# Statistics of half of the next x by ScalarE, and tiles of 128 positions, in an agent-attention block

## The chip, the cores and the metric

The kernel runs on the 8 cores of one Trainium2 chip as one launch. The 32 images are shared out, four to a core, and no core talks to another. The metric is the device time in microseconds of the slowest core. Each core has TensorE (PE in the profile, its loads of the stationary side PEld), VectorE (DVE), ScalarE (ACT), GpSimd (POOL), and SyncE (SP), which here issues all DMAs.

## The reference, cut to what matters

All is float32. `gn` is a group norm over 32 groups of 8 channels, first without and then with weights.

```python
x: (32, 256, 56, 56)              # N = 56*56 = 3136 positions
h = gn(x)
q, k, v = gn(Wq @ h), gn(Wk @ h), gn(Wv @ h)
at = mean of q over cells of 8x8 positions           # 49 agents, 8 heads of 32
agent_attn = softmax(at*s @ k.T + bias1, over positions)
agent_v    = agent_attn @ v                           # 49 x 32 per head
q_attn     = softmax(q*s @ at.T + bias2, over agents)
y = q_attn @ agent_v + depthwise3x3(v) + b
out = x + gn(Wp @ y)
```

## The kernel before

An image is held in SBUF as channels on partitions, in two halves of 128 channels (HALVES), with 3136 positions along the free side. Work goes in CHUNKS = 7 chunks of CHUNK = 448 positions (8 rows). Where positions must lie on partitions (the turned v, the turned agent weights, the scores of the queries), a chunk is cut in SUBS = 4 tiles of SUB = 112 positions, TILES = 28 in all. Every engine has its own hand-written program, and semaphores with counts (class `Count`) tie them; the order on each engine is that in which the code lists the calls.

At the start the bias tables are built from factors: TensorE makes one tile of the query table per matmul (L1233), ScalarE copies it out (L659), and DMA stores it. After tile X_STATS_AFTER TensorE takes the group sums of x, and before tile NORM_X_AFTER ScalarE normalises the first half of x (L656).

Per image (`image(i, prefetch)` on each engine; prefetch is true for all but the last):
1. The projections to q and k (`conv`, L1242), each chunk copied out by ScalarE (`conv_out`, L666), measured by VectorE (`measure`, L859).
2. `turn_v` (L1263): v is transposed to positions on partitions, into VT; ScalarE copies (L685).
3. Two groups of two head pairs. `agent_scores` (L1314) gives scores of agents against 448 positions, VectorE adds the bias and takes maxima (L1065) into one of 16 slots (`unit_at`), ScalarE takes the exponential (`agent_weights`, L716), `turn_weights` (L1324) transposes tile by tile, ScalarE and VectorE copy (L726, L1084), `agent_sums` (L1338) multiplies with v.
4. A loop over chunks c, called the loop here, steps 0 to 6. For chunk c: the scaled weights T2 are turned back (`turn_query`, L1387), ScalarE copies them into P2 (L815), and `attend` (L1426) multiplies with agent_v on top of the depthwise sums (`depthwise`, L1406, or products of ScalarE at L784 and L791 summed by GpSimd at L629). For chunk c+2, `query_scores` (L1285) works in two pairs of tiles, VectorE adds the query bias (`add_query_bias`, L992), takes maxima (`query_maxima`, L1011), GpSimd subtracts them (`shift`, L603), ScalarE takes the exponential (`query_weights`, L731), VectorE sums (`query_sums`, L1111, L1112) and GpSimd scales (`scale`, L609). Then the output projection of chunk c-1 and, from step 4, the v projection of the next image.

The next image's x comes in while the loop begins. In steps 0 and 1 VectorE measures it, seven `bn_stats` of 448 columns per half of the channels (`x_stats`), and `channel_means` brings them together (L866 to L869). In step 2 TensorE sums over groups, VectorE derives scale and shift (`group_means`, `scale_and_shift`), and ScalarE normalises in step 3.

The query bias table of a chunk is loaded from DRAM (`query_bias`, L486 on SyncE) into one of two places behind the loads of v rows for the depthwise part (L509). On ScalarE the step runs: wait for an earlier output, four copies with the next exponential between the second and third, products, output (`attention_out`), copies of the projection.

## Time and profile before

| | |
|---|---|
| median of 2 runs | 887.89 us (885.32 to 890.45) |
| profiled execution | 884.43 us |
| its span on the slowest core, core 2 | 882.6 us |
| spans of the 8 cores | 873.1 to 882.6 us |
| granted TensorE clock of core 2 | 0.976 |
| busy: TensorE, VectorE, ScalarE, GpSimd | 791.6, 628.1, 470.2, 390.0 us |
| DMA moved | 144.14 MB |

The span runs from the first to the last instruction; what lies around it is 1.8 us here. TensorE's matmuls are pipelined, so its busy time is more than what it is bound by. The images begin their projections of q at about 66, 273, 482 and 686 us; the second one's loop lies from 371 to 457 us. A wait in a timeline is shown as idle time in square brackets, with what ended it.

### The profile page before, as it was taken

How to read it: one execution, taken by the hardware profiler on the slowest of the kernel's cores; microseconds unless marked ns; L12 is line 12 of the kernel's file. 1: busy time of each engine (PE TensorE's matmuls, PEld its weight loads, DVE VectorE, ACT ScalarE, POOL GpSimd, SP SyncE). 2: the span in 40 equal slices, each digit the busy share in tenths (PEclk: the TensorE clock that was granted, in tenths of full speed). 3: DMA queues.
4: the chain of work that ended last, by engine and by line, in shares of the span. 5: the costliest groups of instructions: out<-in, count | busy, mean ns of one | idle time of the engine just before them, and what ended most of it. 6: DMA issues, size and time to landing. Idle time of an engine off the chain costs nothing.

```text
span 882.6 us, 16940 instructions; the slowest of 8 cores (873.1 to 882.6 us)
## 1 busy us (share of the span) xinstructions
PE 791.6 (90%) x6544; PEld 432.4 (49%) x6544; DVE 628.1 (71%) x1505; ACT 470.2 (53%) x873; POOL 390.0 (44%) x225
## 2 busy tenths in 40 slices
PE   7699888988999999898999998888999998899991
PEld 3345446644445455644545454645445544664540
DVE  5998677598439867579627977769826887667636
ACT  5433257456537345756645535655654635656654
POOL 0542201386914600357851720258681450149870
PEclk9899999899999999999999999999999999999996
DMA  8838755574505696474532497375640678557513
GB/s 248 317 144 303 200 178 150 125 177 112 157 22 167 184 257 194 127 183 102 138 105 84 167 248 266 109 175 132 145 128 25 205 188 274 172 136 181 127 33 146
DMA packets 64992, 144.14 MB, mean 163 GB/s; under 512 B 6080, under 2 KB 55488, under 8 KB 63760
## 3 DMA queue, kind: packets, MB, share of 16 engines
q1 hardware_dynamic: 64912, 143.05, 57.1%
q8 instruction: 53, 0.87, 0.4%
q14 instruction: 27, 0.22, 0.1%
HBM read 105.54 MB, written 37.49 MB: 162 GB/s over the span
## 4 chain that ended last, share of the span: by engine, by line
PE 57%; DVE 20%; ACT 9%; POOL 4%; issue 4%; DMA 4%; SPq 0%; ACTq 0%; DVEq 0%; POOLq 0%
PE conv L1242 33%; PE sum L1406 6%; PE turn L1324 4%; DMA sb_bias<-query_bias_table 4%; ACT sb_scores L716 4%; PE turn L1387 3%; DVE sb_scores L992 2%; POOL sb_scores L609 2%; PE score L1314 2%; DVE sb_query_sums L1111 2%; DVE sb_chunk_stats_of_x L859 2%; PE conv L1338 2%; PE sum L1314 2%; PE score L1285 2%; PE sum L1426 1%
## 5 line engine op out<-in xcount | busy, mean ns | idle before, releaser
L1242 PE MATMUL conv<-sb_x_norm,sb_weights 128*128 128x448 f32 x672 | 261.5, 546 | 1.3 <-ACT sb_x_norm L656 1.3
L1242 PEld LDWEIGHTS conv<-sb_x_norm,sb_weights 128*128 128x128 f32 x672 | 127.8, 192 | 123.1 <-issue 120.0
L603 POOL TENSOR_TENSOR sb_scores<-sb_scores,sb_query_maxima 112x1568 f32<-112x1568 f32 x28 | 80.0, 2857 | 178.4 <-DVE sb_query_maxima L1004 154.3
L666 ACT COPY sb_k_then_projection<-conv 128x448 f32<-128x448 f32 x112 | 59.6, 532 | 152.4 <-PE conv L1242 152.4
L609 POOL TENSOR_TENSOR sb_scores<-sb_scores,sb_query_sums 112x1568 f32<-112x1568 f32 x28 | 80.0, 2857 | 97.0 <-DVE sb_query_sums L1112 54.1
L629 POOL TENSOR_TENSOR sb_v_by_position<-sb_v_by_position 128x440 f32<-128x440 f32 (+1 forms) x96 | 108.7, 1132 | 10.3
L1406 PE MATMUL sum<-sb_v_by_position,sb_depthwise_diagonals 128*32 128x440 f32 (+1 forms) x1056 | 105.6, 542 | 2.1 <-DMA sb_v_by_position<-v_rows 2.1
L859 DVE BATCH_NORM_STATS2 sb_chunk_stats<-sb_k_then_projection 128x6 f32<-128x448 f32 x112 | 64.9, 618 | 48.8 <-ACT sb_k_then_projection L666 48.7
L992 DVE TENSOR_TENSOR sb_scores<-score,sb_bias 112x392 f32<-112x392 f32 x112 | 57.2, 553 | 54.9 <-PE score L1285 23.4
L1242 PE MATMUL conv<-sb_scores,sb_weights 128*128 128x448 f32 x224 | 91.0, 550 | 0.0
L581 POOL TENSOR_TENSOR sb_k_then_projection<-sb_k_then_projection,sb_scores 128x896 f32<-128x896 f32 x21 | 43.7, 2087 | 94.8 <-ACT sb_k_then_projection L677 63.9
L1387 PE MATMUL turn<-sb_constants,sb_scores 112*113 112x112 f32 x448 | 59.4, 277 | 14.7 <-POOL sb_scores L609 7.1
L716 ACT ACTIVATE sb_scores<-sb_scores,sb_minus_agent_maxima 128x448 f32<-128x448 f32 (+1 forms) x80 | 64.7, 813 | 9.0 <-DVE sb_minus_agent_maxima L1074 9.0
L1324 PE MATMUL turn<-sb_constants,sb_scores 113*112 113x113 f32 x448 | 58.4, 269 | 10.8 <-ACT sb_scores L716 8.1
L1285 PE MATMUL score<-sb_agents_for_q,sb_q 64*112 64x98 f32 x896 | 59.3, 273 | 9.8 <-DVE sb_scores L992 7.2
L1285 PEld LDWEIGHTS score<-sb_agents_for_q,sb_q 64*112 64x112 f32 x896 | 49.8, 178 | 33.9 <-DVE sb_scores L992 16.2
L1387 PEld LDWEIGHTS turn<-sb_constants,sb_scores 112*113 112x113 f32 x448 | 51.3, 184 | 30.1 <-POOL sb_scores L609 13.7
L815 ACT COPY sb_scores<-turn 113x448 f32<-113x448 f32 x112 | 53.9, 530 | 21.4 <-PE turn L1387 21.4
L1242 PEld LDWEIGHTS conv<-sb_scores,sb_weights 128*128 128x128 f32 x224 | 40.6, 190 | 39.8 <-issue 38.6
L1406 PEld LDWEIGHTS sum<-sb_v_by_position,sb_depthwise_diagonals 128*32 128x32 f32 x1056 | 31.2, 110 | 57.8 <-issue 49.9
L731 ACT ACTIVATE sb_scores<-sb_scores 112x1568 f32<-112x1568 f32 x28 | 43.5, 1552 | 26.9 <-POOL sb_scores L603 26.5
L791 ACT ACTIVATE sb_v_by_position<-sb_v_padded,sb_params 128x440 f32<-128x440 f32 (+1 forms) x96 | 55.8, 661 | 0.0
(115 smaller groups left out, 1170.6 us busy)
## 6 DMA issues: line engine op xcount, KB each, us to landing
sb_v_by_position<-v_rows SPq DMA_DIRECT2D x132, 224.0 KB, 4.7
sb_bias<-query_bias_table SPq DMA_DIRECT2D x28, 686.0 KB, 7.1
sb_x_norm<-agent_bias_table SPq DMA_DIRECT2D x40, 448.0 KB, 6.6
sb_x_norm<-x SPq DMA_DIRECT2D x35, 448.0 KB, 5.2
v_rows<-sb_v_padded SPq DMA_DIRECT2D x32, 406.0 KB, 6.6
out<-sb_k_then_projection SPq DMA_DIRECT2D x28, 448.0 KB, 2.9
sb_scores<-x SPq DMA_DIRECT2D x21, 448.0 KB, 4.7
sb_bias<-agent_bias_table SPq DMA_DIRECT2D x16, 448.0 KB, 7.9
```

Of the source, the lines that this page charges most:

```text
L603: pool.tensor_tensor(t2, t2, QM[0:SUB, c % 2, :].unsqueeze(2).broadcast_to([SUB, SUBS * HEADS, AGENTS]), ALU.subtract).then_inc(q_sub.sem, 1)
L609: pool.tensor_tensor(t2, t2, QS[0:SUB, c % 2, :].unsqueeze(2).broadcast_to([SUB, SUBS * HEADS, AGENTS]), ALU.mult).then_inc(q_mul.sem, 1)
L629: pool.tensor_tensor(to, to, product, ALU.add).then_inc(dw_pool.sem, 1)
L666: act.copy(dst[:, t, c * CHUNK:(c + 1) * CHUNK], CV[(n + t) % 2][:, 0:CHUNK]).then_inc(cv_free.sem, 1)
L716: act.activation(scores, scores, ACT.Exp, bias=MINUS_MAX[:, h:h + 1], accum_out=UNIT_SUMS[:, h, p:p + 1]).then_inc(exp1.sem, 1)
L859: dve.bn_stats(stats, src).then_inc(s_stats, 1)
L992: dve.tensor_tensor(to, SC[g][0:SUB, 0:ALL_AGENTS].rearrange("p (s m a) -> p s m a", s=2, a=AGENTS), bias, ALU.add).then_inc(sc_free.sem, 1)
L1242: last = pe.matmul(CV[(n + t) % 2][:, 0:CHUNK], WT[:, j, k, t * P:(t + 1) * P], rhs(k), start=(k == 0), stop=(k == HALVES - 1))
L1285: last = pe.matmul(heads, Q[rows, t, n], agents, start=True, stop=True)
L1324: last = pe.transpose(TR[n % 2][0:SUB, 2 * SLOT * s:2 * SLOT * s + PAIR], unit_scores(k)[0:PAIR, SUB * s:SUB * (s + 1)], ident[0:PAIR, 0:P ...
L1387: last = pe.transpose(TR[n % 2][0:PAIR, SUB * s:SUB * (s + 1)], T2[0:SUB, c % 2, m:m + PAIR], ident[0:SUB, 0:SUB])
L1406: last = pe.matmul(out, DW[:, HALF_PATCHES * t + q, dx, :], rows, start=(dx == 1), stop=False, skip_group_check=True)
```

## The change

It has two parts.

Statistics: of the next x, VectorE measures only the first half of the channels, four chunks in step 0 and three in step 1. For the second half ScalarE runs, over four parts of 896, 896, 896 and 448 positions, a copy and a square, each with an accumulator output (`sums_of_x`): parts 0 and 1 in step 0, parts 2 and 3 in step 1, behind the depthwise products and ahead of the output. Each waits for the one before. A new `means_of_next_x` on VectorE brings both together.

Tiles: SUB is 128, TILES 25 (the last holds 64 positions). The tiles no longer fit the chunks, so a chunk has four or three of them: FIRST_OF_QUERIES begins chunks at tiles 0, 4, 7, 11, 14, 18, 21, and FIRST_OF_WEIGHTS at 0, 3, 7, 10, 14, 17, 21. Slots of agent scores are laid out so that the two chunks of a pair lie side by side, and P2 holds one pair of chunks (896 positions) instead of two chunks.

```diff
-SUB = 112
-SUBS = CHUNK // SUB
-TILES = N // SUB
+SUB = P
+SUBS = -(-CHUNK // SUB)
+TILES = -(-N // SUB)
+FIRST_OF_QUERIES = [(7 * c + 1) // 2 for c in range(CHUNKS)] + [TILES]
+FIRST_OF_WEIGHTS = [7 * c // 2 for c in range(CHUNKS)] + [TILES]
+WINDOW_TILES = 7
...
-X_STATS_AFTER = 4 + 2 * SUBS * FACTORS_FIRST
-NORM_X_AFTER = 2 * SUBS * 3
+X_STATS_AFTER = 4 + WINDOW_TILES * FACTORS_FIRST
+NORM_X_AFTER = WINDOW_TILES * 3
...
+X_PARTS = [slice(2 * CHUNK * k, min(2 * CHUNK * (k + 1), N)) for k in range(-(-CHUNKS // 2))]
...
+        def unit_at(g, c, e):
+            four = c // 2 - g
+            first = QUERY_TABLE if four < 0 else A_P2 + 4 * CHUNK * four if four < 3 else A_XR + 4 * CHUNK
+            return first + (e if c == CHUNKS - 1 else 2 * e + c % 2) * CHUNK
...
-                    sp.dma_start(query_slots(c), b2_dram[c]).then_inc(b2_loaded[c % 2].sem, 16)
+                    m = slice(0, len(query_tiles(c)) * ALL_AGENTS)
+                    sp.dma_start(query_slots(c)[:, m], b2_dram[c][:, m]).then_inc(b2_loaded[c % 2].sem, 16)
...
+                def sums_of_x(parts):
+                    for k in parts:
+                        for power, function in enumerate((ACT.Copy, ACT.Square)):
+                            if k == 0 and power == 0:
+                                act.wait_ge(x_loaded.sem, x_loaded.at(i + 1, CHUNKS))
+                                act.wait_ge(agv.sem, agv.at(i, GROUPS))
+                            if i or k or power:
+                                n = x_sums.at(i, 2 * k + power)
+                                act.wait_ge(x_sums.sem, n)
+                            of = X[:, 1, X_PARTS[k]]
+                            act.activation(X_SCRATCH[:, 0:of.shape[1]], of, function,
+                                           accum_out=XSUMS[:, power, k:k + 1]).then_inc(x_sums.sem, 1)
...
-                    if c >= 2:
-                        act.wait_ge(y_full.sem, y_full.at(i, c - 1))
+                    if c:
+                        act.wait_ge(y_full.sem, y_full.at(i, c - c % 2))
+                    at = SUB * FIRST_OF_QUERIES[c] % (2 * CHUNK)
...
-                        act.copy(P2[0:PAIR, c % 2, p, :], TR[n % 2][0:PAIR, 0:CHUNK]).then_inc(tr_free[n % 2].sem, 1)
+                        act.copy(P2[0:PAIR, p, at:at + width], TR[n % 2][0:PAIR, 0:width]).then_inc(tr_free[n % 2].sem, 1)
                     depthwise_products(c)
+                    if prefetch and c < 2:
+                        sums_of_x(range(2 * c, 2 * c + 2))
...
+            def means_of_next_x(i, before):
+                dve.wait_ge(s_stats, before)
+                chain(dve.bn_aggr(MV[:, 0, :], STX[:, 0, :, :].rearrange("p c s -> p (c s)")))
+                chain(dve.tensor_tensor(SQ[:, 0:1], MV[:, 0, 0:1], MV[:, 0, 0:1], ALU.mult))
+                chain(dve.tensor_tensor(MV[:, 0, 1:2], MV[:, 0, 1:2], SQ[:, 0:1], ALU.add))
+                dve.wait_ge(x_sums.sem, x_sums.at(i, 2 * len(X_PARTS)))
+                chain(dve.tensor_reduce(MV[:, 1, :], XSUMS[:, :, :], AX.X, ALU.add))
+                dve.tensor_scalar(MV[:, 1, :], MV[:, 1, :], 1 / N, None, ALU.mult).then_inc(gn_mv.sem, 1)
...
-                    if prefetch and c < HALVES:
+                    if prefetch and c < 2:
                         if c == 0:
                             dve.wait_ge(x_loaded.sem, x_loaded.at(i + 1, CHUNKS))
-                        for x_chunk in range(CHUNKS):
-                            last = x_stats(c, x_chunk)
-                        if c == HALVES - 1:
-                            channel_means(last, STX)
+                        for x_chunk in range(4 * c, min(4 * (c + 1), CHUNKS)):
+                            last = x_stats(0, x_chunk)
+                        if c == 1:
+                            means_of_next_x(i, last)
...
-                        for s in range(SUBS):
-                            last = pe.transpose(TR[n % 2][0:SUB, 2 * SLOT * s:2 * SLOT * s + PAIR],
-                                                unit_scores(k)[0:PAIR, SUB * s:SUB * (s + 1)], ident[0:PAIR, 0:PAIR])
+                        for s, u in enumerate(weight_tiles(c)):
+                            last = pe.transpose(TR[n % 2][0:rows_of(u), 2 * SLOT * s:2 * SLOT * s + PAIR],
+                                                weights_of_tile(g, c, e, u), ident[0:PAIR, 0:PAIR])
```

The other changed lines give the same loops over `query_tiles(c)` or `weight_tiles(c)` to the scores, sums, turns, copies, maxima, shifts and scales.

## Rows read from the trace of the kernel before

**Rows 1.** the chain of work that ended last, its shares by line
```profile
by line: PE conv L1242 32.5%; PE sum L1406 6.2%; issue 4.3%; PE turn L1324 3.9%; DMA sb_bias<-query_bias_table 3.7%; ACT sb_scores L716 3.6%; PE turn L1387 2.7%; DVE sb_scores L992 2.3%; POOL sb_scores L609 2.2%; PE score L1314 2.2%; DVE sb
```

**Rows 2.** busy us (instructions) of PE, PEld, DVE, ACT, POOL by stage; clock, DMA share, GB/s
```profile
core 2: us, PE busy (x) PEld busy (x) DVE busy (x) ACT busy (x) POOL busy (x), PEclk, DMA share, GB/s
...
337.00:354.00 17.00, 16.75 (x272) 10.32 (x271) 12.72 (x36) 10.38 (x26) 2.68 (x1) 0.90 0.59 188
...
354.00:371.00 17.00, 13.52 (x346) 10.77 (x346) 10.57 (x23) 12.64 (x31) 4.54 (x3) 1.00 0.43 128
...
382.50:390.30 7.80, 7.33 (x78) 3.44 (x76) 6.69 (x11) 3.35 (x6) 5.10 (x3) 1.00 0.99 250
...
424.50:457.40 32.90, 32.12 (x257) 16.50 (x257) 13.68 (x19) 19.68 (x33) 29.10 (x19) 1.00 0.46 125
...
798.00:841.00 43.00, 39.50 (x364) 21.59 (x360) 31.24 (x42) 26.38 (x46) 37.08 (x23) 1.00 0.58 139
```

**Rows 3.** the chain of two stretches: start us, us, engine, tile, line, instructions
```profile
342.49 0.49 PE conv L1338 x32
...
342.98 0.92 PE turn L1324 x8
...
425.58 0.96 PE score L1285 x16
...
426.55 0.97 PE turn L1387 x8
```

**Rows 4.** timeline of TensorE at the turns of v: start us, us, engine line
```profile
327.34 0.65 PE L1263 MATMUL turn<-sb_constants,sb_v_padded 128*112 128x128 f32 x4
327.92 1.02 PE L1314 MATMUL sum<-sb_k_then_projection,sb_agents_for_k 64*128 64x448 f32 x4
```

**Rows 5.** instructions by line and form: count, busy us, mean ns, idle before
```profile
L1387 PEld LDWEIGHTS turn<-sb_constants,sb_scores 112*113 112x113 f32 x448 | 51.3, 184 | 30.1 <-POOL sb_scores L609 13.7 <-issue 7.6 <-DVE sb_group_stats L874 6.7
...
L1324 PEld LDWEIGHTS turn<-sb_constants,sb_scores 113*112 113x112 f32 x448 | 43.4, 135 | 22.4 <-ACT sb_scores L716 19.2
...
L716 ACT ACTIVATE sb_scores<-sb_scores,sb_minus_agent_maxima 128x896 f32<-128x896 f32 x32 | 33.1, 1040 | 0.0
```

**Rows 6.** timeline of VectorE, loop steps 0 to 2 of the second image
```profile
390.34 1.04 DVE L992 TENSOR_TENSOR sb_scores<-score,sb_bias 112x392 f32<-112x392 f32 x2 [1.11 <-DMA sb_bias<-query_bias_table]
...
394.38 1.79 DVE L1011 TENSOR_REDUCE sb_query_maxima<-sb_scores 112x32 f32<-112x1568 f32 x1
...
396.68 3.77 DVE L859 BATCH_NORM_STATS2 sb_chunk_stats_of_x<-sb_x_norm 128x6 f32<-128x448 f32 x7
...
401.07 0.53 DVE L868 TENSOR_TENSOR sb_squares<-sb_channel_stats 128x2 f32<-128x2 f32 x1
...
401.71 1.15 DVE L859 BATCH_NORM_STATS2 sb_chunk_stats<-sb_k_then_projection 128x6 f32<-128x448 f32 x2
...
409.81 1.82 DVE L876 TENSOR_TENSOR sb_squares<-sb_group_stats 128x2 f32<-128x2 f32 x1
```

**Rows 7.** the chain at the load of chunk 3's query table
```profile
382.48 7.74 DMA sb_bias<-query_bias_table
```

**Rows 8.** timeline of GpSimd over the same steps
```profile
399.17 6.24 POOL L629 TENSOR_TENSOR sb_v_by_position<-sb_v_by_position 128x440 f32<-128x440 f32 x5
...
408.76 2.86 POOL L603 TENSOR_TENSOR sb_scores<-sb_scores,sb_query_maxima 112x1568 f32<-112x1568 f32 x1
```

**Rows 9.** timeline of ScalarE over the same steps
```profile
381.20 0.63 ACT L770 ACTIVATE sb_scores<-sum,sb_params 128x448 f32<-128x448 f32 x1 [2.86 <-PE sum L1426]
...
382.67 0.97 ACT L815 COPY sb_scores<-turn 113x448 f32<-113x448 f32 x2 [0.83 <-PE turn L1387]
...
390.21 2.88 ACT L791 ACTIVATE sb_v_by_position<-sb_v_padded,sb_params 128x440 f32<-128x440 f32 x5
...
397.19 0.97 ACT L815 COPY sb_scores<-turn 113x448 f32<-113x448 f32 x2 [0.95 <-PE turn L1387]
```

**Rows 10.** timeline of TensorE at its wait in loop step 2
```profile
403.85 1.03 PE L1285 MATMUL score<-sb_agents_for_q,sb_q 64*112 64x98 f32 x16 [1.09 <-DVE sb_scores L992]
```

**Rows 11.** timeline of ScalarE ahead of the first normalisation of x
```profile
34.96 0.49 ACT L659 COPY sb_bias<-turn 112x392 f32<-112x392 f32 x1 [0.17 <-PE turn L1233]
```

More of the change, by code:

```diff
@@ L70 @@
 UNITS = GROUPS * CHUNKS * IN_GROUP
-UNIT_SLOTS = 16
 UNIT_BANKS = 4
@@ L650, in _ @@
             for u in range(TILES):
-                c, s = u // SUBS, u % SUBS
+                c = [u in query_tiles(k) for k in range(CHUNKS)].index(True)
+                s = u - FIRST_OF_QUERIES[c]
                 if u == NORM_X_AFTER:
@@ L1260, in turn_v @@
                     pe.wait_ge(*turn_free(i, n))
-                    for s in range(SUBS):
-                        v = V_IN[:, t, SUB * (SUBS * u + s):SUB * (SUBS * u + s + 1)]
-                        last = pe.transpose(TR[n % 2][0:SUB, s * P:(s + 1) * P], v, ident)
+                    for s in range(min(SUBS, TILES - SUBS * u)):
+                        of = SUBS * u + s
+                        last = pe.transpose(TR[n % 2][0:rows_of(of), s * P:(s + 1) * P], V_IN[:, t, tile(of)], ident)
                     last.then_inc(tr_full.sem, 1)
@@ L1276, in query_scores @@
                         pe.wait_ge(sc_free.sem, sc_free.at(i, u))
-                        for s in range(2):
-                            n = slice(SUB * (u + s), SUB * (u + s + 1))
+                        tiles = query_tiles(c)[2 * j:2 * j + 2]
+                        for s, of in enumerate(tiles):
                             for t in range(HALVES):
@@ L1282, in query_scores @@
                                     at = s * HALF_AGENTS + t * IN_GROUP * AGENTS
-                                    heads = SC[g][0:SUB, at:at + IN_GROUP * AGENTS]
+                                    heads = SC[g][0:rows_of(of), at:at + IN_GROUP * AGENTS]
                                     agents = M2[rows, t, IN_GROUP * AGENTS * g:IN_GROUP * AGENTS * (g + 1)]
-                                    last = pe.matmul(heads, Q[rows, t, n], agents, start=True, stop=True)
-                                    if s == 1 and t == HALVES - 1:
+                                    last = pe.matmul(heads, Q[rows, t, tile(of)], agents, start=True, stop=True)
+                                    if s == len(tiles) - 1 and t == HALVES - 1:
                                         last.then_inc(sc_full.sem, 1)
@@ L1331, in agent_sums @@
                         pe.wait_ge(*turn_read(i, TR_WEIGHTS + unit(g, c, e)))
-                    for s in range(SUBS):
+                    for s, u in enumerate(weight_tiles(c)):
+                        rows = slice(0, rows_of(u))
                         for e in range(IN_GROUP):
@@ L1384, in turn_query @@
                         pe.wait_ge(*turn_free(i, n))
-                        for s in range(SUBS):
+                        for s, u in enumerate(query_tiles(c)):
+                            rows = rows_of(u)
                             m = s * HEADS * SLOT + 2 * SLOT * p
-                            last = pe.transpose(TR[n % 2][0:PAIR, SUB * s:SUB * (s + 1)],
-                                                T2[0:SUB, c % 2, m:m + PAIR], ident[0:SUB, 0:SUB])
+                            last = pe.transpose(TR[n % 2][0:PAIR, SUB * s:SUB * s + rows],
+                                                T2[0:rows, c % 2, m:m + PAIR], ident[0:rows, 0:rows])
                         last.then_inc(tr_full.sem, 1)
```

121 lines of the change are left out of this document (70 added, 51 removed).

## The prediction

> **What bounds the kernel now.** I read the chain of work that ended last first, split by line, then the busy time by stage, then the timelines of the second of the four images between 371 and 425 us. A third of the chain is the projection matmuls of line 1242, which the change leaves alone. The turns that it touches hold 3.9% (L1324) and 2.7% (L1387); the sums (L1338) and scores (L1285) stand below the last ones shown, 2.2% each at most, so 11% or 97 us in all [rows 1]. A cut of 3 in 28 instructions can't be worth more than about 10 us through TensorE. The stages differ [rows 2]: from 337 to 354 TensorE is busy 16.75 of 17.0 us; from 354 to 371 only 13.52, in turn with ScalarE; from 424.5 to 457.4, 32.12 of 32.9. Between them VectorE is the bound: the chain runs through it from the landing of a bias table at 390.3 to about 424, and in the last image GpSimd is busy 37.08 of 43.0 us.
>
> **Fewer, wider tiles on TensorE.** Now eight turns of weights take 0.92 us (0.115 each, 113 columns streaming, 112 held), 32 records of sums 0.49, 16 of scores 0.96, eight query turns 0.97 (0.121; 112 streaming, 113 held) [rows 3]. A turn of v, with 128 streaming, starts four in 0.58 us, 0.145 each [rows 4]. After the change an image has 25 tiles, not 28.
> - Turns of weights and sums: the streaming side (113, 49) stays, the held side grows from 112 to 128. If a turn keeps its price, 7 × (0.92 + 0.49) × 3/28 = 1.06 us go per group of heads; if it grows with the held columns, nothing goes. In the first group VectorE sits just behind TensorE, in the second ScalarE's exponentials take half of it. I take 0.5 per group, 1.0 per image, 4 images: **-4.0** (bounds 0 and -8.5).
> - Query turns now stream 128. By the turns of v a turn costs 0.145: twelve in a chunk of three tiles 1.74 us against 1.94 now, sixteen in a chunk of four 2.32, so per image 100 × 0.145 = 14.5 against 112 × 0.121 = 13.6. Nothing is saved here, at most 0.9 lost. A chunk of three tiles issues half the second pair of scores, 0.48 us; only chunk 5's lies on a stretch that TensorE bounds (loop step 3). Net **-0.2** for each of three images, -0.6 (bounds +3 and -4).
>
> The loads of held columns are the open point: 135 ns with 112 columns, 184 with 113 [rows 5]. They overlap the streaming now. The Trainium skill ("TensorE: Matmul & The Clock Gate", section LDWEIGHTS) says that a load's time goes with its columns, not its rows. By that rule 25 loads of 128 equal 28 of 112, and where the loads set the pace the terms for turns of weights would be zero. The two rows here, one column apart and 49 ns apart, don't go by columns alone.
>
> **Statistics of the next x, three images.** VectorE measures 14 pieces of 448 columns in two batches of seven. The first (loop step 0) lies in a gap: after it VectorE still waits 1.11 us for a table [rows 6]. So the three pieces taken from it are worth nothing; the cover is the DMA, and 1.6 us is their price without it. The second batch (step 1), 396.68 to 400.45, is on the chain. It keeps three pieces: -4 × 0.53 = -2.12.
> What VectorE does from 390.34 on: the table is that of chunk 3, 588 KB in place of 686. It took 7.74 us with the DMA engines nearly full [rows 7]; in proportion that is -1.1, and at their full rate (98 KB at 250 GB/s [rows 2]) -0.4; I take -0.5. The second pair of adds is half as long (-0.4, from 1.04 for two [rows 6]), the maxima of three tiles go from 1.79 to 1.35 (-0.4), and so do the sums of chunk 3 later (-0.4).
> What is added on VectorE: the mean now needs one aggregate, two operations on one column, a sum over the accumulators and a scaling, about 0.3 + 4 × 0.2 = 1.1 us where VectorE is free, against 1.25 now (400.45 to 401.71). But small operations on VectorE wait for whatever GpSimd is in: at 409.81 one of two columns took 1.82 us and ended at 411.63 [rows 6], together with GpSimd's 408.76 + 2.86 = 411.62 [rows 8]; at 401.07 one took 0.53. The new small operations start near 397.3, when GpSimd is in its shift of chunk 3 (2.1 us long by then) and after it in five products of 1.25 us. Two or three of them each end with one of these, so the mean is ready at about 400.4 in place of 401.7. Of 3.4 us, some 2.1 are given back. VectorE's own gain: -1.3, and -0.4 with the sums, about -1.7.
>
> **The same statistics on ScalarE.** Eight passes per image, a plain copy and a square over 896, 896, 896 and 448 columns, each one waiting for the one before. An exponential over 896 columns takes 1040 ns [rows 5] and its accumulator read 0.09 more of pace; with the wait I take 1.1, and 0.72 for 448. (A page of the Trainium skill, "ScalarE: Activation LUTs", section What ACT_TABLE_LOAD costs, gives 186 ns + 0.833 ns per element without a pointer operand, 0.93 us; its sum would be 0.9 us shorter in all.)
> - Step 0: four long passes, 4.4 us, from 378.33 where the products end. ScalarE then is free until 381.20 [rows 9]. So the output of chunk 0 is read 1.6 us late, at 382.8, and the two copies of chunk 1's turns, now at 382.67, come at 383.4 and 383.8. TensorE wants the first bank at 384.1 and the second half a microsecond on: no cost, 0.3 us to spare. ScalarE then has 4 us until the next exponential.
> - Step 1: two long, two short, 3.65 us, behind the five products that end at 393.1. They end at 396.75. The mean on VectorE doesn't wait for that. But behind them stand the output of chunk 1, two copies of the projection and the two copies of chunk 2's turns, now at 397.19 [rows 9]: they come at 398.4. TensorE's last two query turns of step 2, now at 398.38, slip to 399.0 and 399.4. It now idles 1.09 us for VectorE at 403.85 [rows 10]; with the slip its scores end at about 404.5, so VectorE's 1.7 us shrink to 1.3 or 1.4.
>
> I take -1.4 for each of three images, **-4.2** (bounds: ScalarE slower by half, 0 or +1; VectorE's small operations free of GpSimd and passes of 0.93 us, -3.6).
>
> **The last image** has no statistics. GpSimd's shift and scale cost 2.86 us each for four tiles [rows 8], so 2.14 for three: chunks 3 and 5 give 4 × 0.71 = 2.8. With the table (-0.5) and maxima (-0.4): **-3.7** (bounds -1.5 and -5). **The head**: the first normalisation of x follows 21 table tiles in place of 24, of which 14 in place of 16 come before the statistics: one copy less, 0.49 + 0.17 [rows 11]: **-0.7**.
>
> The new single buffer for turned queries waits for the output two chunks back; TensorE has issued that before it turns the chunk, so no wait is added. The new slots of scores follow the same turns as before.
>
> **Sum**: -4.0 - 0.6 - 4.2 - 3.7 - 0.7 = -13.2. The profiled execution took 884.43 us (span 882.6), which gives 871.2; the median of the two runs is 3.5 higher. From the median: 887.9 - 13.2, about **874 us**.
>
> **Rivals.**
> 1. *More is gained.* Turns keep their price however wide, and the small operations slip between GpSimd's. Then -8.5 for weights, -3 for query turns and scores in four images, -3.6 × 3, -5, -0.7: -28, 860 us; half-way 867. For: the cuts are on all four engines, and what is not taken by one bound may be by the next. Against: [rows 4] and the 1.82 us of [rows 6].
> 2. *Wider tiles cost what they save.* TensorE's terms are zero or +1: about -8, 880 us. For: turns with 128 streaming are the dearest.
> 3. *Slower: the held side sets the pace of the turns.* If a turn with 128 held can't start in less than the 184 ns that the load of 113 takes, the 100 turns of weights take 18.4 us in place of 12.9, and the query turns, whose load is already 184, 14.5 or more; with half of the turns of v +6 per image, 4 × 6 = 24, minus the 8.6 of the other engines: +15, 903 us. It decides from about 150 ns per turn of weights on. Against: query turns load 184 ns already and start every 121.
> 4. *ScalarE becomes the path.* Passes of 1.5 us each make it 1.6 us later in step 0 and 1.2 in step 1: the query turns stall in both, the gain of -1.4 turns into +1.5 per image: 883 us.
>
> **Chances.** Forecast (869 to 879): 0.46. Rival 1: 0.26. Rival 2: 0.15. Rival 3: 0.06. Rival 4: 0.07. The range from 862 to 884 leaves out the far half of rival 1 and rival 3. A measurement of this kernel tells about 2% from no change, so the bounds are 870 and 906: rival 1 and a little of the forecast give faster 0.28; rival 3's far end slower 0.03; same 0.69.
>
> **What would show it.** In the changed profile: eight passes per image of 1.1 us; VectorE's second batch three pieces, followed by a mean that takes 3 us and not 1.1; the wait for chunk 3's table still there at step 0 and near 2.5 us; turns of weights at 0.115 and query turns near 0.145 each; GpSimd at 2.14 us in chunks 1, 3, 5. The forecast is wrong upward if TensorE's turns of weights start more than 0.15 apart, or if it waits for ScalarE at steps 1 and 2 for over a microsecond; downward if the mean's operations take 0.2 us each.

## The result and the profile after

| | before | after |
|---|---|---|
| median of the comparison | 888.84 us (883.67 to 892.09) | 875.29 us (fastest 873.35) |
| ratio, 95% interval | | 0.9867 [0.9829, 0.9904] |
| profiled execution; its slowest core | 884.43; 882.6 us | 875.35; 873.6 us |
| mean span of the 8 cores | 878.6 us | 869.8 us |
| granted TensorE clock of the cores | 0.975 to 0.984 | 0.969 to 0.977 |
| busy: TensorE, VectorE, ScalarE, GpSimd | 791.6, 628.1, 470.2, 390.0 us | 783.4, 605.8, 480.3, 374.1 us |

The kernel is 1.33% faster, within the 2% that count as no change. On another chip, where it was run again (below), the ratio was 0.9902 [0.9874, 0.993]. The two profiled executions differ by 9.1 us. In some executions, on the chip of the first four experiments in nearly all, the cores of one die show a lower granted clock and the time is longer (977.40 us once for the changed kernel): the ratios compare the means of the other executions, and that chip's times stand only beside each other, with no interval and with the stages read from the cores of its other die, 0 to 3.

The page of the changed kernel has this for the chain that ended last, by engine and by line:

```profile
PE 63%; DVE 20%; ACT 9%; issue 4%; POOL 2%; DMA 2%; SPq 0%; ACTq 0%; DVEq 0%
PE conv L1315 32%; PE sum L1481 8%; PE turn L1462 4%; PE turn L1397 4%; PE score L1358 4%; ACT sb_scores L756 3%; PE conv L1412 2%; PE score L1387 2%; PE sum L1501 2%; PE sum L1387 2%; DVE sb_query_maxima L1082 1%; DVE sb_scores L1062 1%; DVE sb_scores L1136 1%; DVE sb_chunk_stats_of_x L918 1%; DVE sb_v_by_position L1003 1%
```

The groups by form, all of core 2 (line, engine, shapes, count, busy us, mean ns):

```profile
L1462 PEld LDWEIGHTS turn<-sb_constants,sb_scores 128*113 128x113 f32 x384 | 46.6, 177 | 25.0 <-issue 10.7 <-POOL sb_scores L647 6.7 <-DVE sb_group_stats L943 4.3
...
L1397 PEld LDWEIGHTS turn<-sb_constants,sb_scores 113*128 113x128 f32 x384 | 40.8, 148 | 21.3 <-ACT sb_scores L756 18.1 <-issue 0.9
...
L641 POOL TENSOR_TENSOR sb_scores<-sb_scores,sb_query_maxima 128x1176 f32<-128x1176 f32 x12 | 26.2, 2187 | 6.5 <-DVE sb_query_maxima L1082 6.5
...
L852 ACT ACTIVATE sb_scores<-sb_x_norm 128x896 f32<-128x896 f32 x18 | 17.0, 947 | 0.4
...
L852 ACT ACTIVATION_READ_ACCUMULATOR sb_scores<-sb_x_norm 128x1 f32 x24 | 4.5, 188 | 0.0
L852 ACT ACTIVATE sb_scores<-sb_x_norm 128x448 f32<-128x448 f32 x6 | 3.5, 578 | 0.2
```

The two loads answer to [rows 5]: 184 ns became 177, 135 became 148. TensorE's timeline of the agent weights and of steps 1 and 2 of the second image:

```profile
326.91 0.30 PE L1336 MATMUL turn<-sb_constants,sb_v_padded 128*64 128x128 f32 x1
328.22 1.16 PE L1397 MATMUL turn<-sb_constants,sb_scores 113*128 113x113 f32 x6 [1.01 <-ACT sb_scores L756]
...
335.12 0.99 PE L1397 MATMUL turn<-sb_constants,sb_scores 113*128 113x113 f32 x8
336.05 1.02 PE L1387 MATMUL score<-sb_k_then_projection,sb_agents_for_k 64*128 64x448 f32 x4
...
344.79 0.69 PE L1412 MATMUL conv<-sb_scores,sb_v_by_position 128*32 128x49 f32 x32 [1.47 <-ACT sb_scores L767]
...
363.93 1.13 PE L1462 MATMUL turn<-sb_constants,sb_scores 128*113 128x128 f32 x8
364.99 4.66 PE L1481 MATMUL sum<-sb_v_by_position,sb_depthwise_diagonals 128*32 128x448 f32 x48
...
370.50 1.14 PE L1358 MATMUL score<-sb_agents_for_q,sb_q 64*128 64x98 f32 x16
371.56 0.91 PE L1462 MATMUL turn<-sb_constants,sb_scores 128*113 128x128 f32 x6
...
387.97 1.10 PE L1462 MATMUL turn<-sb_constants,sb_scores 128*113 128x128 f32 x8 [1.29 <-ACT sb_scores L872]
```

Read starts, not lengths. Eight turns of weights begin at 335.12 and the next group at 336.05: 0.93 us, 0.116 each, as before [rows 3]. Eight query turns take 1.06 us from 363.93 on (0.97 in [rows 3]), sixteen scores 1.06 from 370.50 on (0.96 in [rows 3]). TensorE's wait of 1.09 us for VectorE in step 2 [rows 10] is gone. In its place stands one of 1.29 us at 387.97, in the turns of chunk 2, for ScalarE's copy (L872), which comes behind the passes of ScalarE's step 1.

The same stretches by stage on core 2; columns as in [rows 2]:

```profile
328.20:345.00 16.80, 14.83 (x260) 9.13 (x264) 12.60 (x38) 11.71 (x30) 2.86 (x1) 1.00 0.68 206
345.00:352.00 7.00, 6.96 (x92) 5.93 (x81) 2.07 (x4) 5.42 (x13) 0.00 (x0) 0.56 0.45 172
...
379.90:391.40 11.50, 10.18 (x93) 5.79 (x94) 10.95 (x19) 11.41 (x23) 10.63 (x7) 1.00 0.59 154
```

Two things stand out. Behind the wait of 1.47 us the granted clock is 0.56 for 7 us: nearly all of it at the lower of its two levels, 1.2 GHz in place of 2.4. And from 379.9 to 391.4 ScalarE is busy 11.41 of 11.50 us. ScalarE's timeline of that step shows with what:

```profile
377.50 1.55 ACT L772 ACTIVATE sb_scores<-sb_scores 128x1568 f32<-128x1568 f32 x1 [4.03 <-POOL sb_scores L641]
378.96 0.83 ACT L872 COPY sb_scores<-turn 113x384 f32<-113x384 f32 x2
379.68 2.87 ACT L832 ACTIVATE sb_v_by_position<-sb_v_padded,sb_params 128x440 f32<-128x440 f32 x5
382.46 0.94 ACT L852 ACTIVATE sb_scores<-sb_x_norm 128x896 f32<-128x896 f32 x1
...
385.87 0.61 ACT L811 ACTIVATE sb_scores<-sum,sb_params 128x448 f32<-128x448 f32 x1
386.39 0.95 ACT L705 COPY sb_k_then_projection<-conv 128x448 f32<-128x448 f32 x2
387.22 1.09 ACT L872 COPY sb_scores<-turn 113x512 f32<-113x512 f32 x2
```

The four passes of step 1 hold it from 382.46 to 385.87, and the copy that TensorE waits for comes behind them, at 387.22. Earlier in the step, up to 377.50, ScalarE was idle for 4.03 us. VectorE's timeline of the same time:

```profile
377.68 1.04 DVE L1062 TENSOR_TENSOR sb_scores<-score,sb_bias 128x392 f32<-128x392 f32 x2 [0.45 <-DMA sb_bias<-query_bias_table]
...
384.13 1.67 DVE L918 BATCH_NORM_STATS2 sb_chunk_stats_of_x<-sb_x_norm 128x6 f32<-128x448 f32 x3
385.83 0.35 DVE L933 BATCH_NORM_AGGREGATE sb_channel_stats<-sb_chunk_stats_of_x 128x2 f32<-128x42 f32 x1
386.21 0.16 DVE L934 TENSOR_TENSOR sb_squares<-sb_channel_stats 128x1 f32<-128x1 f32 x1
386.41 1.03 DVE L935 TENSOR_TENSOR sb_channel_stats<-sb_channel_stats,sb_squares 128x1 f32<-128x1 f32 x1
387.48 0.16 DVE L937 TENSOR_REDUCE sb_channel_stats<-sb_agent_weight_sums 128x2 f32<-128x8 f32 x1
387.67 1.04 DVE L938 TENSOR_SCALAR sb_channel_stats<-sb_channel_stats 128x2 f32<-128x2 f32 x1
388.62 1.14 DVE L918 BATCH_NORM_STATS2 sb_chunk_stats<-sb_k_then_projection 128x6 f32<-128x448 f32 x2
```

Against [rows 6]: the batch has three pieces and not seven, and the mean takes 385.83 to 388.62, 2.8 us in place of 1.25: two of its operations, on one and on two columns, take 1.03 and 1.04.

To see where the time went I cut each image at TensorE's first agent scores, first turned weights, last turned agent sum, and at the first output matmul of each chunk, and took the mean lengths in us over cores 0 to 3. Steps are of the three images that prefetch; the last line is the last image's loop. The columns are the kernel before, the changed one and four experiments explained below:

| stage | before | statistics alone | tiles alone | changed | passes in gap | + idle matmuls |
|---|---|---|---|---|---|---|
| agent scores to first turned weights | 11.22 | 11.22 | 10.55 | 10.55 | 10.55 | 10.55 |
| agent weights | 33.30 | 33.07 | 33.41 | 33.11 | 32.78 | 31.89 |
| the same, shortest one (no fall of the clock) | 32.86 | 32.85 | 31.85 | 31.84 | 31.84 | 31.84 |
| output of chunk 0 to chunk 1 | 10.42 | 10.41 | 10.34 | 10.35 | 10.43 | 10.35 |
| chunk 1 to 2 | 10.78 | 11.32 | 10.44 | 11.44 | 10.17 | 10.14 |
| chunk 2 to 3 | 15.95 | 14.91 | 14.04 | 13.53 | 13.66 | 13.66 |
| chunk 3 to 4 | 12.20 | 12.31 | 13.01 | 13.01 | 12.81 | 12.81 |
| chunk 4 to 5, 5 to 6 | 26.53 | 26.53 | 27.16 | 27.16 | 27.17 | 27.17 |
| last image, chunk 0 to 6 | 68.17 | 67.23 | 64.23 | 64.29 | 64.15 | 64.03 |

With tiles of 128 and no fall of the clock in it, a stage repeats within 0.05 us in most images and on every chip, so between those kernels differences of 0.1 us count that no total time would show. With tiles of 112 the steps of the loop scatter more: in the kernel before the step from chunk 1 to 2 takes 10.34 to 12.56 us, mostly the longer the later the table of chunk 3 lands, and with the statistics alone the next one takes 14.36 to 15.37.

### The profile page after: what moved, and what is told of

Read it like the earlier page. It is cut to its first block, busy times and chain, and to the rows that moved or that the text cites. A ratio compares the mean times of both kernels' runs of the same rounds, so it can differ in the third digit from the quotient of the medians.

```text
span 873.6 us, 16145 instructions; the slowest of 8 cores (865.7 to 873.6 us)
## 1 busy us (share of the span) xinstructions
PE 783.4 (90%) x6130; PEld 427.0 (49%) x6130; DVE 605.8 (69%) x1487; ACT 480.3 (55%) x918; POOL 374.1 (43%) x225
## 4 chain that ended last, share of the span: by engine, by line
PE 63%; DVE 20%; ACT 9%; issue 4%; POOL 2%; DMA 2%; SPq 0%; ACTq 0%; DVEq 0%
PE conv L1315 32%; PE sum L1481 8%; PE turn L1462 4%; PE turn L1397 4%; PE score L1358 4%; ACT sb_scores L756 3%; PE conv L1412 2%; PE score L1387 2%; PE sum L1501 2%; PE sum L1387 2%; DVE sb_query_maxima L1082 1%; DVE sb_scores L1062 1%; DVE sb_scores L1136 1%; DVE sb_chunk_stats_of_x L918 1%; DVE sb_v_by_position L1003 1%
## 5 line engine op out<-in xcount | busy, mean ns | idle before, releaser
L641 POOL TENSOR_TENSOR sb_scores<-sb_scores,sb_query_maxima 128x1568 f32<-128x1568 f32 (+1 forms) x28 | 72.0, 2570 | 179.9 <-DVE sb_query_maxima L1074 150.0
L647 POOL TENSOR_TENSOR sb_scores<-sb_scores,sb_query_sums 128x1568 f32<-128x1568 f32 (+1 forms) x28 | 72.0, 2572 | 96.3 <-DVE sb_query_sums L1185 50.4
L1062 DVE TENSOR_TENSOR sb_scores<-score,sb_bias 128x392 f32<-128x392 f32 (+1 forms) x112 | 52.6, 511 | 64.7 <-PE score L1358 35.8
L1358 PE MATMUL score<-sb_agents_for_q,sb_q 64*128 64x98 f32 (+1 forms) x800 | 61.1, 291 | 11.7 <-issue 6.8
L1462 PE MATMUL turn<-sb_constants,sb_scores 128*113 128x128 f32 (+1 forms) x400 | 59.7, 284 | 11.1 <-POOL sb_scores L647 4.3
L1358 PEld LDWEIGHTS score<-sb_agents_for_q,sb_q 64*128 64x128 f32 (+1 forms) x800 | 51.2, 193 | 36.6 <-issue 23.6
L1397 PE MATMUL turn<-sb_constants,sb_scores 113*128 113x113 f32 (+1 forms) x400 | 55.8, 279 | 11.0 <-ACT sb_scores L756 8.1
L1462 PEld LDWEIGHTS turn<-sb_constants,sb_scores 128*113 128x113 f32 (+1 forms) x400 | 49.2, 177 | 27.4 <-issue 9.1
L872 ACT COPY sb_scores<-turn 113x512 f32<-113x512 f32 (+2 forms) x112 | 54.6, 534 | 10.2 <-PE turn L1462 9.8
L705 ACT COPY sb_v_padded<-conv 128x448 f32<-128x448 f32 x56 | 29.7, 530 | 47.2 <-PE conv L1315 47.2
```

The source lines that it names most:

```text
L641: pool.tensor_tensor(t2, t2, QM[:, c % 2, 0:m].unsqueeze(2).broadcast_to([P, m, AGENTS]), ALU.subtract).then_inc(q_sub.sem, 1)
L647: pool.tensor_tensor(t2, t2, QS[:, c % 2, 0:m].unsqueeze(2).broadcast_to([P, m, AGENTS]), ALU.mult).then_inc(q_mul.sem, 1)
L705: act.copy(dst[:, t, c * CHUNK:(c + 1) * CHUNK], CV[(n + t) % 2][:, 0:CHUNK]).then_inc(cv_free.sem, 1)
L1062: dve.tensor_tensor(to, SC[g][:, 0:n * HALF_AGENTS].rearrange("p (s m a) -> p s m a", s=n, a=AGENTS), bias, ALU.add).then_inc(sc_free.sem, 1)
L1358: last = pe.matmul(heads, Q[rows, t, tile(of)], agents, start=True, stop=True)
L1397: last = pe.transpose(TR[n % 2][0:rows_of(u), 2 * SLOT * s:2 * SLOT * s + PAIR], weights_of_tile(g, c, e, u), ident[0:PAIR, 0:PAIR])
```

## The experiments

**The two parts, each alone.** My theory was that both parts bring something; the rival, that one of them brings nothing. `tiles_alone` puts VectorE's statistics back:

```diff
-                    if prefetch and c < 2:
-                        sums_of_x(range(2 * c, 2 * c + 2))
...
-                            last = x_stats(0, x_chunk)
+                            last = x_stats(c, x_chunk)
                         if c == 1:
-                            means_of_next_x(i, last)
+                            channel_means(last, STX)
```

> Tiles of 128 positions, but the statistics of the next x as before: all of it by VectorE in steps 0 and 1, no pass of ScalarE. Nothing of the computation is left out. My theory (two parts that add up): the gain of 1.33% against the kernel before is the wider tiles' alone in the stage before the agent weights (0.66 us per image, four times), in the stage of the agent weights (about 1.0 per image where the granted clock stays full), and in the last image (3.8 in all), against a loss at the end of a chunk with a last tile of 64 rows (0.7 per image); and the statistics bring about 0.5 us per prefetching image. So tiles alone should take 875.3 + 3 x 0.5 to 3 x 1.9, 877 to 881, and steps 2 to 3 of the loop should be as long as in the kernel before (2.4 longer than in the changed one) while step 1 is about as in the kernel before too. Rival A (the statistics are a net zero: ScalarE's two passes cost in steps 0 and 1 what they save in steps 1 to 3): 875.3, and equal to the changed kernel. Rival B (the statistics cost more than they save): below 874.

`sums_alone` adds `sums_of_x` and `means_of_next_x`, as they stand in the change, to the kernel before:

```diff
                     depthwise_products(c)
+                    if prefetch and c < 2:
+                        sums_of_x(range(2 * c, 2 * c + 2))
```

> The kernel before with its tiles of 112, and only the statistics changed: ScalarE sums the second half of the next x and its squares in steps 0 and 1, VectorE adds up the parts. Nothing of the computation is left out. My theory (two parts that add up): the statistics bring 0.5 to 1.9 us per prefetching image, so 1.5 to 5.7 in all and a ratio of 0.994 to 0.998 against the kernel before; steps 0 to 4 of the loop show it in the stage in which the means are worked out (about 2.4 shorter), and lose 0.4 in step 1. Rival A (a net zero): ratio 1.000 within 0.001. Rival B (the gain of the changed kernel is mostly the statistics'): ratio 0.990 or lower, with the tiles worth nearly nothing.

Tiles alone took 892.71 us, statistics alone 901.38, the kernel before 902.94 on that chip: 0.9887 and 0.9983 of it. The changed kernel itself was not run there. By stage, the statistics alone lengthen the step from chunk 1 to 2 by 0.54 us and shorten the next by 1.04: -0.5 per image, between two kernels that scatter by more than this. On top of the wider tiles they cost +1.00 and give -0.51: **+0.5 per image**, in stages that repeat. My theory missed for the changed kernel, and rival B holds: the expected 0.5 to 1.9 per image from the statistics is a loss of 0.5. Nor did tiles alone bring back the old length of chunk 2 to 3, as I had expected: it is 14.04, half a microsecond above the changed kernel and not 2.4. All that the change brings is the wider tiles'.

**What stands in the way in step 1.** Either the passes delay ScalarE's copies, or VectorE's mean, held behind GpSimd, sets the time. `sums_in_gap` moves the passes of step 1 into ScalarE's idle 4 us:

```diff
-                    if prefetch and c < 2:
-                        sums_of_x(range(2 * c, 2 * c + 2))
+                    if prefetch and c == 0:
+                        sums_of_x(range(2))
...
                     for p in range(PAIRS):
+                        if prefetch and c == 1 and p == 2:
+                            sums_of_x(range(2, 4))
                         if p == 2 and c + 1 < CHUNKS:
                             query_weights(c + 1)
```

> The changed kernel with ScalarE's four passes of step 1 (third and fourth part of the second half of the next x) moved within step 1: not ahead of the exponentials, but after the copies of two of the four head pairs, where ScalarE has an idle stretch of about 4 us before the exponentials; they end before VectorE asks for them at the end of step 1 or they don't. Nothing of the computation is left out. Theory 1 (the passes stood in the way: TensorE was idle for 1.29 us behind ScalarE's copy in step 1 of the profiled changed kernel, and the chain of waits ran through the passes): 1.1 to 1.3 us less per prefetching image, 871.4 to 872.0 in all. Theory 2 (what sets the time there is VectorE's working out of the means, its small operations held behind GpSimd's additions; the passes lie beside it): the same as the changed kernel, 875.3 within 0.5, and the idle time moves from the copies to the operations of the means. Theory 3 (the moved passes now end after VectorE has asked for the sums): 1 to 2 us more per image, 878 to 881.

`small_adds` frees GpSimd instead:

```diff
+                            if chunk == 2 and k >= DW_SPLIT and prefetch:
+                                to, product = to[:, 0:1, :], product[:, 0:1, :]
                             pool.tensor_tensor(to, to, product, ALU.add).then_inc(dw_pool.sem, 1)
```

> The changed kernel, with GpSimd's five additions of the depthwise taps of chunk 2 cut to one of the seven rows of output in the three prefetching images: this part of the sum is left out, and GpSimd is free when VectorE works out the means of the next x. Theory 1 (VectorE's small operations of the means wait for GpSimd's additions, and the path runs through them): the operations that took 1.03 to 1.04 us each (the sum over the parts, the scale by 1/N) take 0.2 or less, and the stage from step 1 to step 2 is 1.1 to 1.7 us shorter per prefetching image, 870.2 to 872 in all. Theory 2 (the small operations are shorter but the path runs through ScalarE's passes and copies): the same stages within 0.3 us, 874.5 to 875.5. Theory 3 (the long duration of these operations has nothing to do with GpSimd): they still take 1.03 to 1.04 us.

ScalarE's timeline with the passes in the gap: they end at 379.42, the exponential still waits 0.60 us for GpSimd, and the second pair of copies of the step comes right behind TensorE's turns.

```profile
378.75 0.58 ACT L852 ACTIVATE sb_scores<-sb_x_norm 128x448 f32<-128x448 f32 x1
379.23 0.19 ACT L852 ACTIVATION_READ_ACCUMULATOR sb_scores<-sb_x_norm 128x1 f32 x1
380.02 1.56 ACT L772 ACTIVATE sb_scores<-sb_scores 128x1568 f32<-128x1568 f32 x1 [0.60 <-POOL sb_scores L641]
```

TensorE's turns there have no wait:

```profile
388.07 1.14 PE L1360 MATMUL score<-sb_agents_for_q,sb_q 64*128 64x98 f32 x16
389.14 1.13 PE L1464 MATMUL turn<-sb_constants,sb_scores 128*113 128x128 f32 x8
```

With GpSimd's additions short, VectorE's operations are short too, but TensorE's wait of 1.3 us is where it was:

```profile
389.09 0.23 DVE L937 TENSOR_TENSOR sb_channel_stats<-sb_channel_stats,sb_squares 128x1 f32<-128x1 f32 x1
...
389.54 0.22 DVE L940 TENSOR_SCALAR sb_channel_stats<-sb_channel_stats 128x2 f32<-128x2 f32 x1
...
390.66 1.10 PE L1464 MATMUL turn<-sb_constants,sb_scores 128*113 128x128 f32 x8 [1.30 <-ACT sb_scores L874]
```

The step from chunk 1 to 2 goes from 11.44 to 10.17 with the passes moved (-1.27, +0.13 in the next), and stays at 11.44, with 13.53 behind it, in `small_adds`. So 1.6 us taken off the mean's way were worth nothing, and the passes were the path: theory 1 of the first, theory 2 of the second. The times were 890.19 and 893.11 beside 902.94. That the two operations wait for GpSimd is shown by the same run: 1.03 and 1.04 us became 0.23 and 0.22 with nothing changed but GpSimd's work. The Trainium skill ("GPSIMD Engine Reference", section 1. Specifications) names VectorE operations with two SBUF inputs, or in a mode that uses two ports, as those that contend with GpSimd for SBUF. The addition of L935 has two, and the sum over the parts (L937, one input) took 0.16 in both kernels: for these the traces agree. The scaling of L938 has one input and was held too; whether it ran in such a mode no trace here shows.

**The clock in the agent weights.** At full clock this stage is 1.0 us shorter, as predicted. But in the changed kernel's profile the granted clock falls to half in 20 of the 32 stages (8 cores, 4 images), 17.3 to 18.8 us into it, right behind the wait of 1.47 us. In the kernel before TensorE waits nearly as long at the same place:

```profile
355.19 0.56 PE L1338 MATMUL conv<-sb_scores,sb_v_by_position 112*32 112x49 f32 x32 [1.39 <-ACT sb_scores L726]
```

There only 3 of 32 stages show a fall behind it. `fill_the_wait` puts matmuls that nobody reads into the wait:

```diff
+                fill(3)
                 agent_sums(0, CHUNKS - 1)
...
+                def fill(count):
+                    for _ in range(count):
+                        pe.matmul(CV[1][:, 2 * P:4 * P], WT[:, 0, 0, 0:P], WT[:, 0, 0, :], start=True, stop=True)
```

> The changed kernel with three matmuls added per image, whose results nobody reads (256 columns each, into columns of a PSUM bank that are free at that time), between the sixth and the seventh group of agent sums, where TensorE waits about 1.5 us for ScalarE's copy of turned weights. Theory 1 (the fall of the granted clock to half that 20 of 32 stages of the agent weights show about 17 to 19 us in comes from that wait): the falls of 6.8 us are gone or rare, the stage takes 31.9 to 32.2 us in place of 33.1 in the mean, and the kernel takes 3 to 5 us less than the changed one. Theory 2 (the wider tiles' shorter busy time over the whole stage makes the clock fall, not the one wait): the falls stay or move to another wait of the stage, and the time is the same within 1 us. Theory 3 (the added matmuls reach past the wait): the stage is 0.3 to 1.3 us longer and the kernel 1 to 5 us slower.

TensorE's timeline, in which the three are six records, and the busy times behind it:

```profile
343.56 1.56 PE L1419 MATMUL conv<-sb_weights 128*128 128x256 f32 x6
345.10 0.69 PE L1412 MATMUL conv<-sb_scores,sb_v_by_position 128*32 128x49 f32 x32
...
345.30:352.30 7.00, 6.03 (x132) 4.79 (x121) 3.10 (x7) 5.67 (x14) 0.00 (x0) 1.00 0.45 169
```

The granted clock stays 1.00 where it was 0.56. All falls behind this wait are gone, two others (2.3 us into the stage) are left, the stage takes 31.94 us in the mean of eight cores, and the kernel 872.40 us, 0.9848 [0.9819, 0.9876] of the kernel before on that chip (884.48 us), where the changed kernel once more took 877.60:

> The changed kernel once more, unaltered, on the same chip as the next three, so that they can be compared with it within one chip and not across two. Both theories (that the change's gain of 1.33% is the wider tiles' and that it is the statistics') expect the ratio of the first measurement, 0.983 to 0.990, and stage lengths within 0.05 us of the first profile where the granted clock is full.

Its stages agree with the first profile within 0.05 us where no fall of the clock lies in them, and 23 falls lie behind the wait in its 32 stages of the agent weights. Theory 1 holds. The same matmuls in the kernel before:

> The kernel before, tiles of 112, with the three idle matmuls at the same place; its trace shows the same wait there (1.39 us) but only three falls of the clock behind it in 32 stages, others 1.3 and 34 us into the stage. Theory 1 (the matmuls act only on the falls behind this wait): 3 of 32 falls of 3.4 us gone, 0.1 to 0.3 us per core and so a ratio of 0.999 to 1.001. Theory 2 (they keep the clock up in the whole stage): all 14 falls of the stage gone, 1.5 to 3 us less, 0.997 to 0.998.

886.13 beside 884.63 us, a ratio of 1.0005 [0.9968, 1.0042]: the three falls behind the wait are gone, the others are nearly as frequent as before (five and not seven 1.2 to 1.4 us into the stage, seven and not eight about 34 us behind its start). Theory 1 again: the matmuls act where they stand. Why it falls behind the wait with wide tiles and seldom with narrow ones, whose wait is only 0.08 us shorter, is not settled.

**Both repairs.** `fill_and_gap` joins the last two edits:

> Both edits on the changed kernel: the three idle matmuls of the run before, and ScalarE's four passes of step 1 in the idle stretch behind the first two head pairs' copies. If both theories hold, the effects add up: 3.3 to 3.6 us less from the passes (1.1 to 1.2 per prefetching image) and 3 to 5 from the clock, a ratio of 0.977 to 0.981 against the kernel before. If only the passes do, 0.982 to 0.984; if neither, 0.987.

It took 866.50 us, **0.9791 [0.9763, 0.9818]** of the kernel before, the fastest on that chip. The ratio lies in the range expected if both effects add up. The medians fell by 5.2 us with the idle matmuls (3 to 5 expected) and by 5.9 more with the moved passes (3.3 to 3.6 expected), of which the loops of the three images hold 3.6; the rest lies in no stage that was cut here. On another chip I ran it once more beside the two other homes of the statistics, all three with the idle matmuls:

> The best kernel so far once more on another chip: idle matmuls, and the passes of step 1 in the idle stretch. Ratio 0.977 to 0.981 against the kernel before, as at first; 3.0 us below the kernel with the statistics as before if theory 1 holds, 1 us or less if the first measurement's gain was the clock's alone.

> Tiles of 128 with the statistics as before (VectorE alone), and the three idle matmuls in the wait of the agent weights, so that the granted clock's falls there don't blur the comparison with the next two. The profiles of the runs so far say, for steps 1 to 3 of a prefetching image together (from the first output matmul of chunk 1 to that of chunk 4): 37.6 us with the statistics as before, 37.8 as changed, 36.55 with the passes moved into the idle stretch. Theory 1 (those stages are the whole difference): this kernel is 0.5 us faster than the next one and 3.0 us slower than the one after it. Theory 2 (the statistics bring something outside those stages): it is slower than the next one by 1 us or more.

> The changed kernel with the three idle matmuls, as in the second call, beside the other two on one chip. Theory 1: 0.5 us slower than the kernel with the statistics as before, ratio to the kernel before 0.982 to 0.987. Theory 2: 1 us or more faster than it.

| with idle matmuls, tiles of 128 | time | ratio | mean span | chunk 1 to 4 |
|---|---|---|---|---|
| passes of step 1 ahead of the output (as changed) | 870.44 us | 0.9835 [0.9793, 0.9877] | 863.1 us | 37.8 us |
| statistics by VectorE alone | 869.40 us | 0.9822 [0.9775, 0.9869] | 861.2 us | 37.3 us |
| passes of step 1 in the idle stretch | 865.22 us | 0.9779 [0.9734, 0.9825] | 859.2 us | 36.65 us |

The order is the one that the stages give, though the intervals of the ratios overlap. In the stages the moved passes bring less than I expected over VectorE alone: 0.65 us per image and not 1.0, or 1.9 us in the mean span of the profiled executions and not 3.0. Over all executions that the ratios use, the mean spans are 862.5 with VectorE alone and 859.5 with the moved passes, 3.0 apart, so the totals can't tell the two sizes from each other; the stages can. The chain of waits of the first `fill_and_gap` shows where the path now runs:

```profile
385.33 0.36 DVE sb_channel_stats L935
...
385.91 1.06 DVE sb_channel_stats L937
```

With ScalarE out of the way the path runs through VectorE's batch and the mean, and through the 1.06 us held behind GpSimd. What was worth nothing in `small_adds` should be worth something here. That was not tried.

**The last turn of v.** The change made the first stage 0.66 us shorter in every image, which no step of mine said. Tiles of 128 leave one half tile for the seventh turn of each half of v, and it stands right ahead of the first exponential (one tile at 326.91 above, with a wait of 1.01 us behind it). `last_turn_full` turns the second half of v in the opposite order:

```diff
-                    t, u = n // CHUNKS, n % CHUNKS
+                    t, u = n // CHUNKS, (n if n < CHUNKS else 2 * CHUNKS - 1 - n)
```

> The changed kernel with the turns of the second half of v in the opposite order, so that the last turn ahead of the agent weights has four tiles again, as with tiles of 112, and the one with a single half tile (64 rows) comes seven turns earlier. The work is the same. Theory 1 (the 0.66 us per image that the change gained between the first agent scores and the first turned weights come from the last turn of v being one tile and not four: ScalarE's copy of it, 0.26 us in place of 0.59, and three transposes stand right ahead of the first exponential): that stage is 11.2 us again in place of 10.55, and the stages around it stay. Theory 2 (they come from something else in the wider tiles, for instance the first exponential's or maximum's length): 10.55 as in the changed kernel.

The kernel before turned four tiles there:

```profile
334.87 0.65 PE L1263 MATMUL turn<-sb_constants,sb_v_padded 128*112 128x128 f32 x4
336.85 1.25 PE L1324 MATMUL turn<-sb_constants,sb_scores 113*112 113x113 f32 x8 [1.33 <-ACT sb_scores L716]
```

With `last_turn_full` it is four again:

```profile
329.37 0.66 PE L1336 MATMUL turn<-sb_constants,sb_v_padded 128*128 128x128 f32 x4
331.36 1.16 PE L1397 MATMUL turn<-sb_constants,sb_scores 113*128 113x113 f32 x6 [1.33 <-ACT sb_scores L756]
```

The wait is 1.33 us again, as it was before the change, and the stage 11.23 us in the images without a fall of the clock; the kernel took 881.45 us in one execution. Theory 1 holds. Falls of the clock go with this wait too: where it is 1.33 us, the granted clock falls 0.9 to 2.0 us into the stage of the agent weights in 11 of 32 stages here and in 7 in the kernel before; where it is 1.01 us, in the two profiles of the changed kernel, in none.

## Why the prediction was right, and where it was not

874 us with a range of 862 to 884 was predicted, 875.3 came. The terms, in us over the whole kernel, measured as the mean over eight cores:

| term | predicted | measured |
|---|---|---|
| turns of weights, sums | -4.0 | -4.1 at full clock; as it is -1.3 in the stage, and -0.9 between it and the output of chunk 0 |
| last turn of v ahead of the exponentials | none | -2.7 |
| query turns and scores, statistics, three images | -4.8 | -1.7 |
| last image | -3.7 | -3.8 |
| head | -0.7 | not seen above the clock's scatter in the projections (+1.6) |
| sum, in the mean span | -13.2 | -8.8 |

- *Turns of weights keep their pace with 128 held*: right, 0.116 us, though their load went from 135 to 148 ns. Rival 3 falls. The saving of 1.0 per image is there at full clock. That the clock would take part of it back is a step that I didn't have: in the stages of the agent weights what lies above the full-clock length is 4.3 us per core in the changed kernel and 1.5 in the kernel before. The -0.9 behind the stage is no saving of turns but the clock's: the kernel before has a fall about 34 us behind the first turned weights in 8 of 32 images, the changed one in none, while at full clock this stretch grew from 7.62 to 7.89 us.
- *Query turns near 0.145*: half right. They went from 0.121 to 0.133. The scores, which I had let keep their pace, went from 0.96 to 1.06 for sixteen, and 12.5 pairs of tiles at 1.06 cost per image what 14 at 0.96 did (13.3 and 13.4 us).
- *Eight passes of 1.1 and 0.72 us*: right, 1.08 and 0.70 from start to start. The price of 186 ns + 0.833 ns per element that the Trainium skill gives ("ScalarE: Activation LUTs", section What ACT_TABLE_LOAD costs) makes 933 and 559 ns without the accumulator read; the trace has 947 and 578. Six long and two short passes at those prices are 1.3 us shorter than at mine, and not the 0.9 that the prediction says.
- *Step 0: no cost*: right. The stage from chunk 0 to 1 is 10.35 with them and 10.34 without.
- *Wait for chunk 3's table near 2.5 us*: wrong, 0.45. The table landed 8.1 us after the output of chunk 0 began (377.68), and not 10.2 (390.34 in [rows 6]). The batch of four still fits ahead of it, but the cover was thinner than said.
- *Step 1: **the step that failed.*** I gave VectorE's savings to the path, "-1.3, and -0.4 with the sums", and took 0.3 to 0.4 off for TensorE's slip behind ScalarE. The passes set the path of this step: TensorE waits 1.29 us for the copy behind them, the stage is 1.0 us longer than without them, and the next gives back 0.5. The statistics were worth +0.5 per image and not -1.4. The loop of a prefetching image is shorter all the same, by 0.4 us on cores 0 to 3 and 0.6 on all eight, and that is the tiles' (-0.9 with tiles alone on cores 0 to 3). ScalarE as the path was rival 4, through longer passes. It came with passes of exactly the length predicted.
- *The mean takes 3 us behind GpSimd*: right, 2.8; but off the path, as `small_adds` shows.
- *Last image*: the size is right, -3.8. GpSimd's shift and scale took 2.19 us, 2.14 predicted. The steps to chunks 3 and 5 became 1.7 and 1.9 us shorter, the one to chunk 6 0.7 longer.

Against the forecast the loop missed by +3.1, the weights by +1.8 and head and projections by +2.3, and the last turn of v gave -2.7 and the last image -0.1: +4.4 in all, so the mean span fell by 8.8 us and not by 13.2. The medians of the first chip lie 13.6 apart and those of the second 6.9, the means that the ratios compare 11.9 and 8.7. The level was right, in part by luck: a term of -2.7 that I had not seen made up for over a third of the 7.2 us by which the others fell short. The composition was not right.

## What to carry to other kernels

Ask of work that is moved to a less busy engine where in that engine's order it stands: the same move of work costs 0.5 us per image with four passes ahead of a copy that TensorE waits for, and brings 0.65 with these four a few instructions earlier, in a gap that the timeline shows. An engine can become the path for one step at passes of the expected length; follow the wait of the next engine, not the sum of busy time. And where a saving on TensorE opens or leaves a wait, look at the granted clock behind it before counting the saving.

## What I had not expected of the hardware

- The granted clock falls to half behind a wait of 1.47 us in 20 of 32 stages with tiles of 128, and in 3 of 32 behind one of 1.39 us with tiles of 112. A stage with such a fall takes mostly 33.5 to 33.9 us in place of 31.85. Three matmuls of 256 columns in the wait, read by nobody, keep it up.
- Loads of weights: 177 ns with 128 rows and 113 columns held, 148 with 113 rows and 128 columns. The Trainium skill ("TensorE: Matmul & The Clock Gate", section LDWEIGHTS) lets the time go with the columns alone; this trace has the load with more columns as the shorter one, and the measurement decides. Neither set the pace of the turns.
- Operations on one or two columns of VectorE take 1.03 to 1.06 us behind GpSimd's additions, and 0.22 when these are short. For the two operations of the mean that cost nothing in the changed kernel, as they were off the path.
